# Edge parts of k and q joined where rows are written, turned one-hots compared from broadcast rows, and the cutting of edge attributes moved out of the scores stage

**Trace summary.** The page is one execution under the profiler, slowest core; times in us unless marked ns, Lnnn a source line. Parts: engine busy times, 40 slices in busy tenths (PEclk is TensorE's granted clock), DMA queues, the critical chain, the costliest instruction groups (busy, mean ns, idle before and its releaser), DMA issues. The chain is left out here.

```text
span 2331.4 us, 46274 instructions
## 1 busy us (share of the span) xinstructions
PE 1540.0 (66%) x7740; PEld 891.5 (38%) x7741; DVE 1608.3 (69%) x5178; ACT 797.7 (34%) x1928; POOL 1269.1 (54%) x1473
## 2 busy tenths in 40 slices
PE   1671665556565288999930388880577788878796
PEld 0321333333233156666630255550233334434453
DVE  2995766566563077888879888999566665665387
ACT  1661555445454144444420365650001000000143
POOL 0662777777777543333300288881577777777200
PEclk9885787888888688899965699995689887887798
DMA  5002777766765244344300377772333333333300
GB/s 152 8 1 69 227 238 233 231 220 218 230 205 168 75 102 95 86 93 91 72 0 0 93 215 215 215 200 91 105 104 104 104 104 103 103 104 104 47 23 33
DMA packets 263807, 284.50 MB, mean 122 GB/s; under 512 B 100372, under 2 KB 224435, under 8 KB 263362
## 3 DMA queue, kind: packets, MB, share of 16 engines
q1 hardware_dynamic: 217106, 147.09, 24.2%
q0 software_dynamic: 46592, 136.19, 17.8%
HBM read 189.86 MB, written 102.13 MB: 125 GB/s over the span
## 5 line engine op out<-in xcount | busy, mean ns | idle before, releaser
L966 POOL DMA_INDIRECT rows<-exchange_row,exchange_idx x416 | 431.2, 1037 | 168.1 <-issue 88.1
L1651 POOL DMA_INDIRECT neighbours_nbr<-h_rows,neighbours_nb_idx x416 | 398.7, 958 | 187.0 <-issue 68.6
L1688 PE MATMUL neighbours_nb_ps<-neighbours_nbr,neighbours_oh 128*128 128x272 f32 x832 | 300.5, 474 | 104.1 <-DMA neighbours_nbr<-h_rows,neighbours_nb_idx 47.0
L1455 POOL TENSOR_TENSOR attend_msg<-attend_val,scores_or_h 128x512 f32<-128x512 f32 x208 | 213.5, 1059 | 206.1 <-DMA attend_val<-rows 187.8
L1748 DVE TENSOR_TENSOR acc<-acc,neighbours_nb_ps 128x272 f32 x416 | 179.2, 431 | 183.4 <-PE neighbours_nb_ps L1688 182.1
L954 PE MATMUL exchange_psV<-tab,exchange_ohT 128*128 x1248 | 274.5, 387 | 6.5 <-ACT exchange_row L911 5.4
L1501 PE MATMUL attend_att_ps<-attend_msg,attend_oh 128*128 128x272 f32 x832 | 220.6, 414 | 46.0 <-DVE acc L1534 27.8
L1688 PEld LDWEIGHTS neighbours_nb_ps<-neighbours_nbr,neighbours_oh 128*128 128x128 f32 x832 | 150.5, 210 | 237.0 <-DVE neighbours_nbr L1734 188.6
L1225 ACT ACTIVATE scores_turnedT<-scores_psT 128x256 bf16<-128x256 bf16 x416 | 159.7, 384 | 232.4 <-PE scores_psT L1193 232.4
L911 ACT ACTIVATE exchange_row<-exchange_psV 128x384 f32<-128x384 f32 x416 | 190.2, 499 | 57.3 <-PE exchange_psV L954 38.1
L1213 PE MATMUL scores_psQ<-tab,scores_turnedT 128*128 x1248 | 203.5, 240 | 0.1
(11 more groups left out here) (293 smaller groups left out, 3010.8 us busy)
## 6 DMA issues: line engine op xcount, KB each, us to landing
attend_val<-rows SPq DMA_DIRECT2D x416, 128.0 KB
scores_km<-rows SPq DMA_DIRECT2D x416, 76.0 KB
scores_or_h<-loT SPq DMA_DIRECT2D x25, 512.0 KB
scores_or_h<-keyT SPq DMA_DIRECT2D x25, 512.0 KB
exchange_rec_in<-recs SPq DMA_DIRECT2D x416, 12.0 KB
rows<-exchange_row,exchange_idx POOLq DMA_INDIRECT x416
neighbours_nbr<-h_rows,neighbours_nb_idx POOLq DMA_INDIRECT x416, 2.8
recs<-exchange_made SPq DMA_DIRECT2D x24, 192.0 KB
```

What stands on the lines that cost most here:

```text
L966: pool.indirect_dma_start(out=s.rows, out_offset=bass.IndirectOffsetOnAxis(ap=idx[:, j // G % 4, j % G:j % G + 1], axis=0), in_=row[:, j % ...
L1455: pool.tensor_tensor(msg[:, half, q:q + 2, 0:DIM].rearrange("p g (h d) -> p g h d", h=H), val[:, group, q:q + 2, :].rearrange("p g (h d) - ...
L1651: pool.indirect_dma_start(out=nbr[half * G + q][:, 0:DIM], out_offset=None, in_=s.h_dram, in_offset=bass.IndirectOffsetOnAxis(ap=idx[:, gr ...
L1688: pe.matmul(ps[q % 4][:, 0:LW], oh[:, half, q, :], nbr[half * G + q][:, :], start=True, stop=True).then_inc(summed, 1)
```

**Timings so far.**

- time, median of 3 runs: 2328.31 us (2326.73 to 2330.63)
- the profiled execution: its time, its span: 2333.33 us, 2331.4 us
- busy in the span: TensorE products, TensorE weight loads: 1540.0 us (66%), 891.5 us (38%)
- busy in the span: VectorE, ScalarE, GpSimd: 1608.3 us (69%), 797.7 us (34%), 1269.1 us (54%)
- mean granted clock of TensorE: 0.824
- DMA: 284.50 MB, mean 122 GB/s

**Task.**

```python
qkv = x @ Wqkv + bqkv                       # N x 512
s, t = (edge_index[0], edge_index[1])       # src, dst (dst is sorted)
qe = q[s] * SCALE
ke = k[t]
ke = ke + (edge_attr @ Wk_rpe + bk_rpe).reshape(e, H, D)
qe = qe + (edge_attr @ Wq_rpe + bq_rpe).reshape(e, H, D)
compat = jnp.einsum('ehd,ehd->eh', qe, ke)
attn = _segment_softmax(compat, s, n)
msg = (v[t] * attn[..., None]).reshape(e, DIM)
out = jax.ops.segment_sum(msg, s, num_segments=n)
```

**Change tried.**

- `rows` holds v, the finished k and the edge part of q (512 words instead of 408). The exchange stage adds the edge parts by one product with the turned attribute parts `A6T`, and TensorE's look-up of v and k adds to the same accumulator.
- The attributes come turned from the host (`attrT`), are cut into three bf16 parts in the count stage, and are stored (`attrs3`).
- Turned one-hots are no longer made by a compare, a transpose and a copy: a row of node numbers is broadcast to 128 partitions by a transfer and compared with the partition's number, 2048 slots at once. In the exchange these are the destinations by edge (`loD`), kept in a ring of four batches; in the scores stage the source of each slot (`slotT`), which the exchange stage computes from the counts.
- The records become four planes (source, destination, type, rank), stored and loaded by plane, and turned by one small transpose per eight chunks.
- The counts go through HBM instead of staying in SBUF.
- The scores stage has three look-up products per chunk, a sum, a product and a reduction on VectorE, and loads on two queues; GpSimd has nothing to do in it.

```diff
-ROW = DIM + DH + REC
-KM = DH + REC
-RA = RP + 1
+ROW = DIM + 2 * DH
+A6 = 6 * RP + 3
+WRAP = 4 * BATCH
...
+                    whole = (NB - 1) * BATCH
+                    for k, of in ((0, s.meta[0]), (1, s.meta[1]), (2, s.meta[2])):
+                        sp.dma_start(s.planes[k, 0:whole].rearrange("(n p c) -> p n c", p=P, c=K),
+                                     of[:, 0:EC - K].rearrange("p (n c) -> p n c", c=K)).then_inc(kept, 16)
+                        sp.dma_start(s.planes[k, whole:E].rearrange("(p c) -> p c", c=K), of[0:ENDP, EC - K:]).then_inc(kept, 16)
+                    sp.dma_start(s.loD[0:whole].rearrange("(n p c) -> p n c", p=P, c=K),
+                                 s.loD_b[:, 0:EC - K].rearrange("p (n c) -> p n c", c=K)).then_inc(kept, 16)
+                    sp.dma_start(s.loD[whole:E].rearrange("(p c) -> p c", c=K), s.loD_b[0:ENDP, EC - K:]).then_inc(kept, 16)
+                    for presorted, source in ((s.sorted, io["attrT"]), (s.unsorted, s.attrT)):
+                        with when(sp, presorted):
+                            for i in range(CN):
+                                if i >= CB:
+                                    sp.wait_ge(cut_lo, i - CB + 1)
+                                sp.dma_start(cuts[i % CB][:, 0, :], grid(source)[:, i * CW:(i + 1) * CW]).then_inc(attr_in[i % CB], 16)
+                                if i >= CB - 1:
+                                    store_cut(i - CB + 1)
+                    for i in range(CN - CB + 1, CN):
+                        store_cut(i)
...
+                        i = t - 4
+                        if 0 <= i < CN:
+                            pool.wait_ge(cut_hi, i + 1)
+                            pool.tensor_tensor(cuts[i % CB][:, 1, :], cuts[i % CB][:, 0, :], cut3[i % CB][:, 0, :], ALU.subtract).then_inc(cut_rest, 1)
+                        if 1 <= i <= CN:
+                            pool.wait_ge(cut_mid, i)
+                            pool.tensor_tensor(cut3[(i - 1) % CB][:, 2, :], cuts[(i - 1) % CB][:, 1, :], cut3[(i - 1) % CB][:, 1, :],
+                                               ALU.subtract).then_inc(cut_lo, 1)
...
+                def load_columns(n):
+                    if n >= 4:
+                        done_with(sp, n - 4)
+                    to, of = slice(n % 4 * BATCH, n % 4 * BATCH + width(n)), slice(n * BATCH, n * BATCH + width(n))
+                    sp.dma_start(hot[:, to], s.loD[None, of].to_broadcast([P, width(n)])).then_inc(lod_in[n % 4], 16)
+                    if n == 0:
+                        sp.wait_ge(ones_set, 1)
+                    for a, b in ((0, 3), (3, 5), (5, 6)):
+                        sp.dma_start(A6T[a * RP:b * RP, to], s.attrs3[0:(b - a) * RP, of]).then_inc(attr_in[n % 4], 16)
+                        if n % 4 == 0 and n:
+                            sp.dma_start(A6T[a * RP:b * RP, WRAP:], s.attrs3[0:(b - a) * RP, of.start:of.start + P]).then_inc(attr_in[n % 4], 16)
...
                 def store(n):
                     sp.wait_ge(ranked, n + 1)
-                    sp.wait_ge(rec_made, 2 * n + 2)
                     rows = P if n + 1 < NB else ENDP
-                    sp.dma_start(s.recs[n * BATCH:n * BATCH + rows * K, :].rearrange("(p c) k -> p (c k)", p=rows),
-                                 made[n % 2][0:rows, :, :].rearrange("p c k -> p (c k)")).then_inc(stored[n % 2], 16)
+                    sp.dma_start(s.planes[3, n * BATCH:n * BATCH + rows * K].rearrange("(p c) -> p c", p=rows),
+                                 rank_of[0:rows, n % 2, :]).then_inc(stored[n % 2], 16)
                     sp.wait_ge(stored[n % 2], 16 * (n // 2 + 1))
 
                 def load_records(g):
                     sp.load(first, s.start_of[1][0:1, g * G:(g + 1) * G])
                     if g >= 4:
-                        sp.wait_ge(copied, 2 * (g - 3))
+                        sp.wait_ge(turned, g - 3)
                     for q in range(G):
                         at = sp.snap(first[q], min_val=0, max_val=E)
-                        sp.dma_start(rec[:, g % 4, q, :], s.recs[bass.ds(at, P), :]).then_inc(rec_in[g % 4], 16)
+                        sp.dma_start(rec[4 * q:4 * q + 4, g % 4, :], s.planes[:, bass.ds(at, P)]).then_inc(rec_in[g % 4], 16)
...
-                def turned_copies(g):
-                    act.wait_ge(turned, g + 1)
-                    if g >= 2:
-                        act.wait_ge(fetched, (g - 1) * G)
-                    for half in range(2):
-                        q = slice(half * 4, half * 4 + 4)
-                        act.activation(ohT[:, g % 2, q, :], psT[g % 2][:, q, :], ACT.Copy).then_inc(ohT_made, 1)
...
+                    act.activation(row[:, j % RING, :], psV[j % 4][:, :], ACT.Copy).then_inc(evicted, 1)
...
                 def turn(g):
-                    pe.wait_ge(oh_made, g + 1)
+                    pe.wait_ge(rec_in[g % 4], 16 * G * (g // 4 + 1))
                     if g >= 2:
-                        pe.wait_ge(ohT_made, 2 * (g - 1))
-                    for q in range(G):
-                        last = pe.transpose(psT[g % 2][:, q, :], oh[:, g % 2, q, :], s.ident_b[:, :])
-                    last.then_inc(turned, 1)
+                        pe.wait_ge(kept, g - 1)
+                    pe.transpose(psX[g % 2][:, 0:4 * G], rec[:, g % 4, :],
+                                 s.ident[0:4 * G, 0:4 * G]).then_inc(turned, 1)
...
+                    if at == 0 and n < NB:
+                        pe.wait_ge(hot_made, n + 1)
+                        pe.wait_ge(attr_in[n % 4], attr_sent(n))
+                        if n:
+                            pe.wait_ge(wrapped, n // 4)
+                    if j >= 4:
+                        pe.wait_ge(evicted, j - 3)
+                    t = pe.snap(tile[q], min_val=0, max_val=NT - 1)
+                    c = pe.snap(off[q], min_val=0, max_val=WRAP - 1)
+                    ps, chunk = psV[j % 4], hot[:, bass.ds(c, P)]
+                    pe.matmul(ps[:, DIM:ROW], A6T[:, bass.ds(c, P)], s.parts[0:A6, 0:2 * DH], start=True, stop=False,
+                              skip_group_check=True)
+                    for a in range(3):
+                        last = pe.matmul(ps[:, 0:DIM + DH], chunk, s.tab[:, bass.ds(t, 1), a, 0:DIM + DH], start=False,
+                                         stop=(a == 2), skip_group_check=True)
+                    last.then_inc(fetched, 1)
...
+                def onehots(n):
+                    dve.wait_ge(lod_in[n % 4], 16 * (n // 4 + 1))
+                    to = slice(n % 4 * BATCH, n % 4 * BATCH + width(n))
+                    dve.tensor_scalar(hot[:, to], hot[:, to], s.pcol[:, :], None, ALU.is_equal).then_inc(hot_made, 1)
...
-                    for q in range(G):
-                        ins = dve.tensor_scalar(oh[:, g % 2, q, :], s.iota_b[:, :], s.relD[:, g * G + q:g * G + q + 1], None,
-                                                ALU.is_equal)
-                    ins.then_inc(oh_made, 1)
-
-                def copies(g):
-                    for half in range(2):
-                        q, j = slice(half * 4, half * 4 + 4), g * G + half * 4
-                        slot_free(dve, j)
-                        dve.tensor_copy(row[:, j % RING:j % RING + 4, DIM + DH:ROW], rec[:, g % 4, q, :]).then_inc(copied, 1)
...
+def stage_scores(nc, s):
+
+    SPAN = 16
+    NS = J // SPAN
+    QUAD = 4
...
+        def load_group(engine, first, g):
+            engine.load(first, s.start_of[0][0:1, g * G:(g + 1) * G])
+            if g >= 4:
+                engine.wait_ge(multiplied, 2 * (g - 3))
+            for q in range(G):
+                at = engine.snap(first[q], min_val=0, max_val=E)
+                engine.dma_start(kq[:, g % 4, q, :], s.rows[bass.ds(at, P), DIM:ROW]).then_inc(kq_in[g % 4], 16)
...
+                def load_nodes(b):
+                    if b >= 3:
+                        sp.wait_ge(fetched, (b - 2) * SPAN // QUAD)
+                    sp.dma_start(hot[:, b % 3, :], s.slotT[None, b * SPAN * P:(b + 1) * SPAN * P].to_broadcast([P, SPAN * P])).then_inc(node_in[b % 3], 16)
...
-                        pool.tensor_copy(part(0), attr).then_inc(cut_hi, G)
-                        pool.tensor_tensor(rest[:, :, :], attr, part(0), ALU.subtract).then_inc(cut_rest, G)
-                        pool.tensor_copy(part(1), rest[:, :, :]).then_inc(cut_mid, G)
-                        pool.tensor_tensor(part(2), rest[:, :, :], part(1), ALU.subtract).then_inc(cut_lo, G)
-                        pool.tensor_copy(part(3, 2), part(0, 2)).then_inc(cut_mids, G)
-                        pool.tensor_copy(part(5), part(0)).then_inc(cut, G)
...
+                    for a in range(3):
+                        last = pe.matmul(psQ[r % 8][:, j % QUAD, :], hot[:, b % 3, j % SPAN * P:(j % SPAN + 1) * P],
+                                         s.tab[:, bass.ds(t, 1), a, DIM + DH:], start=(a == 0), stop=(a == 2),
```

(97 more changed lines are left out.)

563 lines of the change are left out of this document (314 added, 249 removed).

**After the run.** Change in run time: -1.3%.

The changed kernel takes 2297.34 us (median of 4 runs, 2296.28 to 2298.93) against 2329.04 us for the kernel before (4 runs taken beside them): a ratio of 0.9865, 95% interval 0.9848 to 0.9882, or 31.7 us less.

The account below looks back on a forecast made before the run. TensorE was taken to bound the old scores stage, VectorE and transfers the new one, GpSimd the exchange, VectorE the count stage. Terms -100 + 20 + 30 = -50 us gave 2275 us, range 2190 to 2370.

Parts of the forecast that it names:

- -100 (scores): Scores stage: about 357 us for 416 chunks before, 260 us after with imperfect overlap, so about 100 us less.
- +20 (exchange): Exchange stage: GpSimd's scatters still set it; larger rows and 12.8 MB of broadcast one-hot rows were charged 20 us.
- +30 (count): Count stage: 15 cuts beyond GpSimd's idle time, and ScalarE waiting for loads behind small stores, were charged 30 us.
- The step that failed in the scores stage: Scores stage before: TensorE, busy 88.69 us of 100, was taken as the limit, at 0.86 us a chunk.
- VectorE's new work, 226 us: Scores stage after: sums and products 143 us, reductions 63 us and wide one-hots 20 us make 226 us on VectorE.
- the transfers, forecast at 240 us: Scores stage after: 54.5 MB need 198 us at a full share, with 13.6 MB of broadcast slots about 240 us.
- The danger that the forecast named: Exchange stage: records behind larger broadcasts stall TensorE 6 us in 25 batches, 150 us, total about 2410 us; slower 0.21.
- the room that the forecast saw in GpSimd's idle time: Count stage: GpSimd gains 60 us of cuts, of which about 27 us go beyond its idle time.
- The loads queued behind small stores: Count stage: in-order ScalarE waits for loads queued behind small stores, part of the plus 30 us.

**Why the prediction was right, and where its terms were off.**

The forecast was 2275 us with 2190 to 2370; 2297.3 came out. The sum was -100 (scores), +20 (exchange), +30 (count), that is -50; the trace has -148, +51 and +63, and small changes elsewhere. The direction, and the stage that decides it, were right. That the total came so near is partly luck: the terms were off by 48, 31 and 33 us, and the errors nearly cancel.

**The main cause** of the 31.7 us is the shorter scores stage: 349.5 us before, 201.1 after, from first to last product on VectorE. The chunks' work left VectorE and TensorE: VectorE's busy time in the stage fell from 284 to 197 us, and it is busy for 98% of what is left. Putting the one-hot compares back on VectorE alone made the stage 60 us longer and the kernel 66, putting TensorE's old number of columns back alone made the stage 45 us longer and the kernel 47. About 41 us of the 148 have another cause: the change wrote the stage's loops out. The old kernel with only that done takes 2288.9 us, its scores stage 308.8 us, with VectorE's work unchanged. Whether the waits on register values or the ends of the loops held it was not tried, and neither were two of these edits together.

**The step that failed in the scores stage** is that TensorE set the old stage, read from 88.69 busy us of 100 in its window. With as many columns put back into the new stage TensorE takes 246 us for it, not 350, and is busy for 215 us of them where the old stage showed 317, at a granted clock of 1.00 against 0.91. So its busy share was no measure of work that had to be done; what made the old records longer isn't shown. The old stage written out was 309 us long, with VectorE busy for 284 of them. VectorE's new work, 226 us from mean durations, was 197 us of busy time, since successive instructions overlap. And the transfers, forecast at 240 us from the attend stage's pace, were done in 201: two issuing engines moved 319 GB/s. They have no room left (a DMA share of 0.97), but VectorE waited for them less than 1 us. The Trainium skill says (DMA: Bandwidth & Descriptors, Issuing engines are not separate DMA queues) that a second issuing engine only saves the time of issuing, usually small beside the transfer. The trace agrees on the kind and not on the size: a load of 128 KB costs SyncE about 0.55 us to issue (8.34 us for 15), and with all loads on SyncE the stage moved 242 GB/s and the kernel took 67 us more.

**The exchange** was charged 20 us for larger rows and fuller transfers, with GpSimd's scatters setting the pace as before. It lost 51 us, and not for that: the scatters no longer set the pace. GpSimd's idle time until ScalarE had evicted a row rose from 79.0 to 131.7 us. The danger that the forecast named as the strongest way to a slower kernel, records that wait in the queue behind the columns and stop TensorE in each batch, is what happened: 27 stops, 136.7 us of TensorE's time. It was priced at 150 us and cost a third of that. TensorE's stops alone are no measure of it: before, it stood still 208.7 us between 260 and 760 us, for one-hots of VectorE, which itself waited for scatters to free places. Two orders made the loss, in series. The ranks and the counts wait in one queue behind the columns, and TensorE asks for the records 4 and 8 chunks sooner than before. Moving the columns to another queue alone gave 9 us, turning the records later alone gave 2, both together 52; GpSimd's idle time for rows was then 66.6 us, and the stage was back at 558.5 us against 558.4 before. The larger rows cost nothing: a scatter takes 1024 ns against 1037.

**The count stage** was charged 30 us and lost 63, 48 of them between its first and last one-hots. The step that failed is the room that the forecast saw in GpSimd's idle time: of 60 us of cuts only 27 were to be felt. The cuts took 50 us of GpSimd's time, less than forecast, and about as much was felt (48 us), because that idle time is a wait for ScalarE in each step and stayed: 40.9 us after, 36.7 before. With the cuts, ScalarE waits for GpSimd as well, 63.4 us in 15 stops, and a step grew from 5.10 to 8.60 us. Without the subtractions and ScalarE's second cut the kernel takes 47 us less and the one-hots have their old pace. Taking away ScalarE's wait for the cuts alone, with the second cut one step later, gave nothing (2295.6 us): another limit lies just under it. In that run the engines work side by side, a cut takes 3.42 instead of 1.69 us and a one-hot 3.24 instead of 2.28, and GpSimd is busy for 7.8 us of each step of 8.45. The Trainium skill (SBUF — State Buffer, Who interferes with whom) has VectorE's instructions with two inputs in SBUF contend with GpSimd's reads; the 3.24 and 3.42 us of that run agree. The loads queued behind small stores, the other reason given, didn't show as a wait in the changed kernel; with the second cut later ScalarE did wait for the attributes' loads, 20.6 us in 10 stops. About 15 us between the last one-hot and the first eviction (80.5 against 65.8 us) have no explanation that was tested. Most of them stay in the kernel without the cuts (78.2 us).

**What to carry to other kernels.**

A busy share near 90% doesn't show that an engine sets a stage: put its work back alone, or write the loop out, and measure. When a change moves work into an earlier stage, don't count an engine's idle time as room before it is known what the engine waits for there; where two engines wait for each other in every step, added work lengthens the step. When small transfers that steer the work share a queue with large ones, look at what else is wanted at that moment: taking away one of two waits in series shows nothing.

**What the runs showed of the hardware that was not expected.**

- The loops alone: the same scores stage takes 349.5 us with loops and register waits, and 308.8 us written out.
- TensorE's granted clock in the scores stage fell from 0.91 to 0.51 of full speed, the 1.2 GHz level, with 172 of 201 us busy. It cost next to nothing there: VectorE waited 3.3 us for TensorE's products. With four more products a chunk, and 215 of 246 us busy, it was 1.00.
- A scatter of 128 rows on GpSimd took 1037 ns with 1632-byte rows and 1024 ns with 2048-byte rows.
- GpSimd's 128x512 subtraction of two SBUF inputs in the kernel before took 2.16 us beside VectorE's one-hots and 1.15 us where none ran (the last three of 25), while the one-hot of 128x2048 stayed at 2.28 us.
